# Projection units in quarters across stage joints, weights split earlier, next norms' transposes at a stage's end

**Profiler page.** How to read it: one execution, slowest core, us unless ns; L and a number is a source line. 1 busy time by engine, 2 the same in 40 slices (tenths; PEclk the granted TensorE clock), 3 DMA queues, 4 the chain that set the end, 5 groups by cost and what they waited for, 6 DMA issues and landing times. The chain is left out here.

```text
span 1158.3 us, 18331 instructions
## 1 busy us (share of the span) xinstructions
PE 1094.8 (95%) x7382; PEld 842.1 (73%) x7382; DVE 553.7 (48%) x1144; ACT 471.2 (41%) x894; POOL 251.2 (22%) x237
## 2 busy tenths in 40 slices
PE   7999999999999999999999999999899987798977
PEld 5657777777777777788877887675577765677856
DVE  5112222222224544346464226767165567369687
ACT  4433344455553333431103222764265665244331
POOL 0001011000000000232444650960020002176342
PEclk9999999999999999999999999999999999799989
DMA  8123424242423333417222315541746452120021
GB/s 315 36 94 128 148 74 148 74 165 93 172 61 119 119 124 114 176 63 257 84 82 82 94 52 210 180 145 56 312 172 244 148 200 74 46 82 20 1 73 37
DMA packets 59141, 141.12 MB, mean 122 GB/s; under 512 B 5424, under 2 KB 14768, under 8 KB 53424
## 3 DMA queue, kind: packets, MB, share of 16 engines
q1 hardware_dynamic: 47968, 110.31, 27.6%
q10 hardware_dynamic: 11088, 29.63, 6.8%
HBM read 101.12 MB, written 38.80 MB: 121 GB/s over the span
## 5 line engine op out<-in xcount | busy, mean ns | idle before, releaser
L243 PE MATMUL bank<-ahead_ctx_hi,ahead_w_hi 128*128 128x512 f32 x384 | 157.3, 410 | 10.3 <-DVE ahead_w_lo L834 8.0
L243 PE MATMUL bank<-ahead_ctx_hi,ahead_w_lo 128*128 128x512 f32 x384 | 151.5, 395 | 0.0
L243 PE MATMUL bank<-ahead_ctx_lo,ahead_w_hi 128*128 128x512 f32 x384 | 151.5, 394 | 0.0
L880 DVE COPY xa_q_all<-bank 128x128 f32<-128x128 f32 x32 | 9.3, 291 | 211.7 <-PE bank L678 211.6
L243 PE MATMUL bank<-xa_wv_hi,ahead_ctx_hi 128*128 128x512 f32 x256 | 99.8, 390 | 0.0
L243 PE MATMUL bank<-xa_wv_lo,ahead_ctx_hi 128*128 128x512 f32 x256 | 99.6, 389 | 0.0
L243 PE MATMUL bank<-xa_wv_hi,ahead_ctx_lo 128*128 128x512 f32 x256 | 99.6, 389 | 0.0
L462 ACT ACTIVATE xa_v<-bank 128x512 f32<-128x512 f32 x64 | 38.2, 598 | 133.8 <-PE bank L243 133.7
L243 PEld LDWEIGHTS bank<-ahead_ctx_hi,ahead_w_hi 128*128 128x128 f32 x384 | 73.3, 191 | 26.5 <-DVE ahead_ctx_lo L439 8.0
L243 PEld LDWEIGHTS bank<-ahead_ctx_hi,ahead_w_lo 128*128 128x128 f32 x384 | 73.1, 190 | 16.0
L243 PEld LDWEIGHTS bank<-ahead_ctx_lo,ahead_w_hi 128*128 128x128 f32 x384 | 73.4, 191 | 14.4 <-issue 0.2
(11 more groups left out here) (297 smaller groups left out, 2374.9 us busy)
## 6 DMA issues: line engine op xcount, KB each, us to landing
ahead_staging<-in_ff_w SPq DMA_DIRECT2D x32, 512.0 KB, 4.7
ahead_kv_d<-ahead_staging ACTq DMA_DIRECT2D x64, 256.0 KB, 2.0
xa_kv<-ahead_kv_d SPq DMA_DIRECT2D x16, 1024.0 KB, 7.8
xa_ctx_raw<-in_ctxT SPq DMA_DIRECT2D x32, 256.0 KB, 3.3
ahead_ctx_d<-ahead_ctx_hi SPq DMA_DIRECT2D x6, 1024.0 KB, 4.4
ahead_ctx_d<-ahead_ctx_lo SPq DMA_DIRECT2D x6, 1024.0 KB, 6.4
ahead_ctx_hi<-ahead_ctx_d ACTq DMA_DIRECT2D x6, 1024.0 KB, 7.8
ahead_ctx_lo<-ahead_ctx_d ACTq DMA_DIRECT2D x6, 1024.0 KB, 11.5
```

The lines of the kernel that those rows point to most:

```text
L243: last = pe.matmul(out, lhsT[i], rhs[j], start=start and n == 0, stop=stop and n == 2)
L880: dve.tensor_copy(q_all[:, 2 * g:2 * g + 2, S * b:S * b + S], core.bank[BO][:, 0:2 * S].rearrange("p (c s) -> p c s", c=2)).then_inc(o_don ...
```

**Old kernel.**

| what | value |
|---|---|
| median of 3 runs | 1156.97 us (1156.04 to 1157.49) |
| profiled execution, its span | 1160.08 us, 1158.3 us |
| TensorE busy | 1094.8 us (95%) |
| VectorE, ScalarE, GpSimd busy | 553.7, 471.2, 251.2 us |
| TensorE waiting for xa_o_lo at the transposes of the second attention | 10.9 us, 5 times |
| TensorE waiting at the start of retention, of channel mix | 5.1 us, 3.1 us |
| TensorE waiting for masked products in retention (rn_am, GpSimd) | 1.6 us |
| channel mix: mixing operation early, late (L2367) | 0.67 us, 1.78 us |

**Reference program.**

```python
x = x + _L0_xattn_ref(_layernorm(x), ctx_1024, ...)   # 16 heads of 64, keys 512
x = x + _L0_attn_ref(_layernorm(x), ...)              # sequence mixer, 512 -> 2048 -> 512
x = x + _L0_ffn_ref(_layernorm(x), ...)               # ternary weights, 512 -> 2048 -> 512
x = x + _L1_xattn_ref(_layernorm(x), ctx_1024, ...)   # 16 heads of 32
x = x + _L1_attn_ref(_layernorm(x), ...)              # retention: S = rho*S + (1-rho)*v k^T
x = x + _L1_ffn_ref(_layernorm(x), ...)               # channel mix: sigmoid(xr Wr) * (relu(xk Wk)^2 Wv)
return x
```

**Patch.** All units use banks 6 and 7, so a unit may begin in one stage and end in the next, and quarters are placed one by one. Of the 256 quarters, 22 are now in the first attention (before 20), 49 in the mixer (43), 104 in the ternary stage (97) and 81 in the second attention (96). In the second attention's loop the slots before group 0 and after groups 0 to 9 had eight quarters each and later groups none; now the slot before group 0 and those of groups 0 to 3 have eight, group 4 has seven, groups 5 to 11 four. GpSimd splits all 24 later weight tiles in the first attention (8 before) and both halves go to DRAM; the channel stage and the first four retention tiles load halves, without GpSimd. The updates of x in the last groups come before the normalising of a group, one group later. TensorE transposes the next stage's normalised tokens before the barrier, at the end of the second attention and of retention, and retention's output goes tile by tile.

```diff
+    BANKS = (6, 7)
-    def tensor(self, pe, banks, quarters):
+    def tensor(self, pe, place, quarters):
+        self.complete[place] = (self.quarters + quarters) // NC
...
-    def scalar(self, act, banks, units=1):
-        for _ in range(units):
+    def scalar(self, act, place):
+        while self.units < self.complete[place]:
...
 # first attention
-        if 2 <= G <= 9:
-            self.spill_later(sp, G - 2)
-        if 1 <= G <= 8:
-            self.load_later(sp, G - 1)
+        if G < self.LATER_SLOTS:
+            for j in range(self.LATER * G, self.LATER * (G + 1)):
+                self.spill_later(sp, j)
+                if j + 2 < len(self.later):
+                    self.load_later(sp, j + 2)
...
-                for j in range(8):
+                for j in range(len(self.later)):
                     self.split_later(pool, j)
...
-                ahead.tensor(pe, AHEAD, 4)
+                ahead.tensor(pe, "xa0 end", 6)
...
 # second attention
-            EARLY = (6, 2)
-            left = B * ahead.UNITS - ahead.units - 1 - sum(EARLY) // 4
-            def ahead_units(G):
-                return max(0, min(2, left - 2 * (G + 1)))
+            EARLY = (3, 2, 1)
+            left = NC * B * ahead.UNITS - ahead.quarters - sum(EARLY)
+            LAST = 11
+            more = left - NC * (LAST + 2)
+            def quarters_at(G):
+                return NC + min(NC, more - NC * (G + 1)) * (more > NC * (G + 1)) if G <= LAST else 0
...
+                pe.wait_ge(s_done, pairs * B)
+                transpose_next(pe, core, RETENTION_TR, TILES, next_z)
...
-                pool.wait_ge(ahead.ps, ahead.UNITS * (B - 1))
-                self.head.gpsimd(pool, 0)
...
+                    if G - 2 in TILE_AT:
+                        update(TILE_AT[G - 2])
                     for r in range(per_ch):
                         normalise(G, r)
-                    if G - 1 in TILE_AT:
-                        update(TILE_AT[G - 1])
...
+def transpose_next(pe, core, banks, order, ready):
+    for i, t in enumerate(order):
+        pe.wait_ge(ready, i + 1)
+        for c in range(NC):
+            pe.transpose(core.bank[banks[c]][:, t * P:(t + 1) * P], core.z[:, t, c * P:(c + 1) * P],
+                         core.const("ident"))
...
 # ternary stage
-        EARLY, PER_M, BETWEEN, LATE, END = 16 - MIXER_END, 3, (3, 1, 2), 2, 1
+        EARLY, PER_M, BETWEEN, LATE, LAST, END = 10, 3, (12, 4, 8), 8, 3, 7
...
 # retention
-            transpose_to_chunks(pe, core, TR, z, None, 0, tr_ps)
...
-            for cs, t in tail_order(NC):
+            for t in range(NT):
                 n = slice(t * P, (t + 1) * P)
-                for c in cs:
+                for c in range(NC):
...
+            transpose_next(pe, core, CHANNEL_TR, range(NT), next_z)
...
-            head.gpsimd(pool, 1)
...
 # channel mix
+            for i in range(REST):
+                sp.dma_start(w[:, i, :, :].bitcast(F32), head.halves_d[2 * head.HEAD + i]).then_inc(w_in[i], 16)
...
-            transpose_to_chunks(pe, core, TR, z, None, 0, tr_ps)
...
-            pool.wait_ge(lo_done, 2)
-            stream.gpsimd(pool)
```

More of the change, by code:

```diff
@@ L104, in close_stage, with __init__, place, load @@
     core.stage_semaphores = []
-class HeadWeights:
-    TILES = 4
-    def __init__(self, core, hi, lo):
+class SplitTiles:
+    HEAD = 4
+    def __init__(self, core, sources, first, second):
         nc = core.nc
[L114 to L135, removed]
+        self.sources, self.places = sources, (first, second)
+        self.halves_d = nc.dram_tensor("tiles_d", (len(sources), P, 2, 512), F32).ap()
+        self.loaded = [nc.alloc_semaphore(name=f"head_loaded{i}") for i in range(self.HEAD)]
+    def place(self, i):
+        return self.places[i // 2][:, 2 * (i % 2):2 * (i % 2) + 2, :]
+    def load(self, sp, stage):
+        for i in range(self.HEAD):
+            sp.dma_start(self.place(i).bitcast(F32), self.halves_d[self.HEAD * stage + i]).then_inc(self.loaded[i], 16)
     def take(self, pe, stage, i):
-        pe.wait_ge(self.split, self.TILES * stage + i + 1)
-        return self.hi[:, i, :], self.lo[:, i, :]
+        pe.wait_ge(self.loaded[i], 16 * (stage + 1))
+        return self.place(i)[:, 0, :], self.place(i)[:, 1, :]
 class NextNorm:
@@ L354, with __init__ @@
     LAST = 4 * (B - 1)
-    AHEAD = (0, 7)
-    def __init__(self, core, ahead, ternary, ctxT, w_q, w_k, w_v, w_o, mask, later_k, later_v):
+    LATER, LATER_SLOTS = 3, 8
+    def __init__(self, core, ahead, ternary, ctxT, w_q, w_k, w_v, w_o, mask, later_k, later_v, tiles):
         self.core, self.ahead, self.ternary, self.ctxT, self.mask = core, ahead, ternary, ctxT, mask
         self.w_q, self.w_k, self.w_v, self.w_o = w_q, w_k, w_v, w_o
-        self.later = later_k, later_v
+        self.later = [w.rearrange("(p c) n -> p c n", c=NC)[:, c, :] for w in (later_k, later_v) for c in range(NC)]
+        self.halves_d = [ahead.w_d[j] for j in range(2 * NC)] + [tiles.halves_d[j] for j in range(len(tiles.sources))]
+        self.later += tiles.sources
+        assert len(self.later) == self.LATER * self.LATER_SLOTS
         self.v_units = [(kc, h) for kc in range(4) for h in range(2)]
@@ L383, in load_later @@
     def load_later(self, sp, j):
-        src = self.later[j // NC].rearrange("(p c) n -> p c n", c=NC)[:, j % NC, :]
-        sp.dma_start(self.ahead.staging[:, 0, :], src).then_inc(self.later_in, 16)
+        if j >= 2:
+            sp.wait_ge(self.later_out[j % 2], 16 * (j // 2))
+        sp.dma_start(self.ahead.staging[:, 2 * (j % 2) + 1, :], self.later[j]).then_inc(self.later_in[j % 2], 16)
     def spill_later(self, sp, j):
         sp.wait_ge(self.later_lo, j + 1)
[L389 to L392, removed]
+        sp.dma_start(self.halves_d[j],
+                     self.ahead.staging[:, 2 * (j % 2):2 * (j % 2) + 2, :]).then_inc(self.later_out[j % 2], 16)
     def split_later(self, pool, j):
[L395 to L399, removed]
+        hi, lo = [self.ahead.staging[:, 2 * (j % 2) + i, :] for i in range(2)]
+        pool.wait_ge(self.later_in[j % 2], 16 * (j // 2 + 1))
+        pool.tensor_scalar(hi.bitcast(F32R), lo, 1.0, 0.0, ALU.mult, ALU.add).then_inc(self.later_hi, 1)
         pool.wait_ge(self.later_hi, j + 1)
-        pool.tensor_tensor(lo.bitcast(F32R), raw, hi, ALU.subtract).then_inc(self.later_lo, 1)
+        pool.tensor_tensor(lo.bitcast(F32R), lo, hi, ALU.subtract).then_inc(self.later_lo, 1)
     def sync_for_later(self, sp, G):
@@ L408, in sync_for_later @@
             self.spill_ctx(sp, G // 4 + 1)
-        if 2 <= G <= 9:
-            self.spill_later(sp, G - 2)
-        if 1 <= G <= 8:
-            self.load_later(sp, G - 1)
+        if G == 0:
+            self.load_later(sp, 0)
+            self.load_later(sp, 1)
+        if G < self.LATER_SLOTS:
[3 more added lines that the diff above has]
+                    self.load_later(sp, j + 2)
         if 10 <= G < 18:
             if G == 10:
-                sp.wait_ge(self.later_out, 32 * 8)
+                for i in range(2):
+                    sp.wait_ge(self.later_out[i], 16 * (len(self.later) // 2))
             for n in range(2 * (G - 10), 2 * (G - 10) + 2):
@@ L704, in _ @@
                     if G >= self.LAST:
-                        ahead.tensor(pe, AHEAD, 4)
+                        ahead.tensor(pe, ("xa0", G), 4)
                 values(ALL - 1)
@@ L800, in _ @@
                         split_out_hi(G - 2)
-                    ahead.scalar(act, AHEAD, G >= self.LAST)
+                    if G >= self.LAST:
+                        ahead.scalar(act, ("xa0", G))
                     for kind, i in tasks(b, g):
@@ L933, with __init__ @@
     GROUPS = N_CH // 2
-    def __init__(self, core, ahead, head, next_weights, w_q, w_o, mask):
-        self.core, self.ahead, self.head, self.next_weights = core, ahead, head, next_weights
+    def __init__(self, core, ahead, head, w_q, w_o, mask):
+        self.core, self.ahead, self.head = core, ahead, head
         self.w_q, self.w_o, self.mask = w_q, w_o, mask
@@ L974, in run @@
             TILE_AT = {12: 0, 13: 1, 14: 2}
-            BS, BT, BO, AHEAD = (1, 2, 3, 4), (5, 6), 5, (0, 7)
-            ZT, QB, Y = (5, 6), (2, 3), (1, 2, 3, 4)
-            EARLY = (6, 2)
-            left = B * ahead.UNITS - ahead.units - 1 - sum(EARLY) // 4
-            def ahead_units(G):
-                return max(0, min(2, left - 2 * (G + 1)))
-            assert not ahead_units(12)
+            BS, BT, BO, BY = (0, 1, 2, 3), (4, 5), 4, ahead.BANKS
+            ZT, QB = (4, 5), (2, 3)
+            EARLY = (3, 2, 1)
+            left = NC * B * ahead.UNITS - ahead.quarters - sum(EARLY)
+            LAST = 11
+            more = left - NC * (LAST + 2)
+            assert more >= 0
+            def quarters_at(G):
+                return NC + min(NC, more - NC * (G + 1)) * (more > NC * (G + 1)) if G <= LAST else 0
+            assert sum(quarters_at(G) for G in range(-1, ALL)) == left
```

(118 more changed lines are left out.)

108 lines of the change are left out of this document (52 added, 56 removed).

**Forecast.** TensorE was taken to bound the first four stages and to wait for other engines in late second attention, joints and channel mix; -8.6 - 2 + 5 - 6.5 - 3 - 1.5, about -16.5 us, gave 1142 us, range 1132 to 1150.

**Effect.** New time over old: 0.9754, so faster.

The changed kernel took 1128.99 us (median of 4 runs, 1127.67 to 1133.04) where the kernel before took 1157.23 us in the same comparison: ratio 0.9754, 95% interval 0.9717 to 0.9791. That is 28.2 us less. The forecast was 1142 us.

A forecast was written before the change was run, and what follows sets the result against it.

The forecast's parts named there:

- Length of a group without quarters: Second attention: a group without quarters lasts 8.4 us, so groups 5 to 9 fall from 10.0 to 8.4; 8.6 us off.
- Quarters moved to earlier stages: Stages before the second attention: 15 quarters, 10.4 us of TensorE, come back there; 5 us filled and 5 us added.
- Updates out of the loop: Second attention: updates moved out of the loop's tail give perhaps 2 us.
- GpSimd off the last stages: Without GpSimd's weight splitting, channel mix gains 6.5 us; retention, with four tiles' splitting gone ahead of its masks, gains 3 us.
- TensorE becomes the limit of channel mix: Channel mix: without splitting, 144 matmuls take 33 us, begun near 1114 and ending near 1148 instead of 1154.4 us.
- Transposes ahead of the barriers: Joints into retention and channel mix: transposing the next stage's tokens before the barriers takes 1.5 us off together.

**Why the prediction was wrong: right places, three terms mis-sized, one that came to nothing.**

The forecast was 1142 us, in a range of 1132 to 1150; 1129.0 us was measured, 28.2 us less than before, where the forecast's terms add up to 16.5. The direction was right, and so were the places and the mechanisms, but for the joints. What failed is the size of the terms, above all that of the quarters: the forecast gained 8.6 us in the second attention and paid 5 us for the quarters moved to earlier stages, 3.6 us net, and with number and packing of the quarters put back the kernel took 1138.2 us, so they are worth 9.2 us.

The gain has two main causes of like size and a smaller one. GpSimd no longer splits weights beside VectorE: with splits of a constant tile put back on it in the last three stages, whose results nothing reads and which change nothing but VectorE's pace and the time at which GpSimd gets to retention's masks, the kernel took 1140.4 us, 11.4 us more. The quarters of the second attention are fewer and dealt out more evenly: 9.2 us. VectorE's updates of x are out of the late groups' loop: 6.7 us. Together that is 27.3 of the 28.2 us. By the spans of the profiled executions the three are 9.9, 11.3 and 4.7 us, so the first two cannot be ranked.

- **Length of a group without quarters: mis-sized.** It was read as 8.4 us from one pair of starts in the kernel before. It is 7.36 us, as neighbouring empty groups show when the quarters are packed eight to a slot again. In the group that was read, TensorE's clock had fallen and the transposes took longer. These rows of the kernel before are the transposes of three neighbouring groups, then come two windows (the clock is the third number from the end):

```profile
945.23 1.09 PE L1064 MATMUL bank<-consts,xa_prob 128*128 128x128 f32 x8
...
952.62 3.60 PE L1064 MATMUL bank<-consts,xa_prob 128*128 128x128 f32 x16 [2.00 <-DVE xa_o_lo L1204]
...
961.06 1.06 PE L1064 MATMUL bank<-consts,xa_prob 128*128 128x128 f32 x8 [2.01 <-DVE xa_o_lo L1204]
```

```profile
951.00:953.00 2.00, 0.38 (x3) 0.41 (x4) 1.91 (x8) 0.23 (x2) 0.00 (x0) 0.96 0.80 323
953.00:955.00 2.00, 2.00 (x11) 1.67 (x9) 1.91 (x8) 1.19 (x2) 0.00 (x0) 0.50 0.06 17
```

  The 16 transposes took 3.6 us there, and 2.5 us at the full clock in the changed kernel. By the starts of the transposes the empty group just ahead of it lasted 7.39 us (945.23 to 952.62), so the right length stood in the trace of the kernel before. Groups 5 to 9 therefore fell from 10.03 to 7.36 us, 13.3 us in all and not the forecast 8.

- **Quarters moved to earlier stages: too high a price.** The forecast added 5 us for the 15 quarters, half of their time on TensorE. The loop of the second attention begins 2.35 us later in the changed kernel than in the kernel before. With the old counts of quarters and the rest of the change it begins at 852.26 us, so the 13 quarters moved ahead of the loop cost 2.9 us and not 5. The rest fell into waits, as forecast; one new wait of 3.2 us for ScalarE's copy of a unit in the ternary stage was not foreseen.

- **Updates out of the loop: too small.** They were put down at 2 us, with no sum behind it. Put back alone they cost 6.7 us by the medians and 4.7 us by the spans; each of three groups lasts 8.89 us with an update before its transposes and 7.36 us without.

- **GpSimd off the last stages: right.** Forecast 6.5 us for channel mix and 3 us for retention. With the unread splits put back, channel mix's products took 41.5 us instead of 34.5 us, and retention, from its sums of squares to channel mix's first product, 89.6 us instead of 85.7 us. The forecast that TensorE becomes the limit of channel mix held: its 144 matmuls are one piece of 34.5 us in the chain that ended last. The splitting that was moved to the first attention cost nothing there: with the old counts of quarters the second attention's first product with the values starts at 852.26 us, in the kernel before at 852.85 us. The Trainium skill, SBUF — State Buffer, section Who interferes with whom, says that a VectorE instruction with two SBUF inputs contends with a GpSimd instruction that reads SBUF, and that one in a two-port mode, which a cast can enter, contends with GpSimd. The traces agree in the slowing: the mix of two SBUF operands takes 0.75 us alone and up to 1.78 us beside the splits, the cast 0.43 and up to 1.42 us; in which mode the cast ran no run shows.

- **Transposes ahead of the barriers: nothing.** 1.5 us were forecast. With them put back behind the barriers, and with retention's output in its old order, the kernel took 1127.6 us, which the noise does not tell from 1129.0 us. The step that failed is that a shorter joint is time gained: in these two traces the clock took it back, with 0.54 instead of 1.00 in the first 6 us of retention (2.6 us up to the sums of squares) and 34.5 instead of 33.0 us for channel mix's products.

What stays open: the 0.9 us between the sum of the three parts and the whole (2.3 us with the -1.4 us of the transposes counted), which intervals of 2 to 5 us to either side do not resolve, and how much of the late groups' slowness in the kernel before was GpSimd's splitting there. VectorE's normalising took 0.65 to 1.31 us beside it and 0.49 us otherwise, in the one group that lasted 10.2 us (transposes at 961.06 and 971.26 us). The next two groups, with an update each but no splitting, lasted 8.88 us, so about 1.3 us is an estimate; no run put splits back in that place.

**What to carry to other kernels.**

Fill work (here the quarters, matmuls that depend on nothing in the loop) should be dealt out evenly up to the slack of the loop it stands in: here four quarters per group were free and the next four cost 2.67 us, so two full groups and two empty ones were worse than four half-filled ones. Before a period is taken from a trace, look at the granted clock in that stretch and at a second period. Work of GpSimd that nothing waits for can still sit on the critical path, through the engine beside it.

**What the runs showed of the hardware that was not expected.**

TensorE's granted clock can take back what a shorter joint gives. At the joint to retention, with the transposes behind the barrier, all 16 ran from 982.2 us on, directly ahead of the products at 984.2 us; TensorE was busy for 1.90 of the 5 us before 984 us, and the clock stayed at 1.00. In the changed kernel twelve of them ran at 978.5 us and the last four at 981.5 us, and the products began at 983.8 us after 1.65 us of idle time; TensorE was busy for 2.02 of the 5.2 us before 984 us, and the clock was at half until about 990 us. In these two traces sixteen transposes just ahead of the products were thus as good as having them done already. It is not a fixed price: with the transposes ahead and the updates put back, the products followed the same 1.65 us of idle time at the full clock. What decides between the two no run here shows. The Trainium skill, TensorE: Matmul & The Clock Gate, section What's actually happening, says that the gate has only two levels; the traces agree, with 0.50 from 985 to 989 us and 1.00 from 991 us on in the changed kernel, and 0.86 between them in a stretch that holds both.
